# Cross-attention in a decoder layer: joint 64x64 query and key projections, values computed before the loop

### What is the reference?

```python
x = _layernorm(x + attn(x, Wq, Wk, Wv, Wo))
x = _layernorm(x + xattn(x, ctx_2048, ...))
x = _layernorm(x + ffn(x, ...))          # 8 experts, top 2, and a shared one

def xattn(x, c, Wq, bq, Wk, bk, Wv, bv, Wo, bo):
    proj = lambda inp, W, b: einsum('oc,bct->bot', W, inp) + b[None, :, None]
    q = rotary(split_heads(proj(x, Wq, bq)))     # t * cos + rot(t) * sin
    k = rotary(split_heads(proj(c, Wk, bk)))
    v = split_heads(proj(c, Wv, bv))
    p = softmax(einsum('bhtc,bhsc->bhts', q, k) / sqrt(8))
    return proj(merge(einsum('bhts,bhsc->bhtc', p, v)), Wo, bo)
```

### Which lines change?

Queries and keys of a pair are projected together: each 128x128 product becomes two 64x64 ones, and the context is loaded with the two sequences of a pair in exchanged halves, so that the query products use the diagonal quarters of the array and the key products the other two. Queries go to bank 0, keys to bank 1. The values of all pairs are projected ahead of the loop, in two calls behind the last self-attention steps, copied by ScalarE to `vraw` and spread by GpSimd into `vst` pair by pair. The first cross-attention step now follows the last self-attention step. The first scores use three banks. The maxima are turned by four products with a float32r identity into two groups of four rows, in banks 0 and 1 by turns, and sent in one transfer instead of two. In the loop the bias of the queries is added by ScalarE and their rotation factors multiplied by GpSimd; the keys stay on VectorE. The weight split of the experts on GpSimd is spread over more steps, and transposes, sums and residual rows move to other places within a step.

```diff
-        nmax = sb("nmax", [P, 2, 2, XH])
-        mrow = sb("mrow", [XH, 2, D], F32R)
+        nmax = sb("nmax", [P, 2, 2, XH], F32R)
+        ident_r = sb("ident_r", [P, P], F32R)
+        mrow = sb("mrow", [XH // 2, 2, 2, D], F32R)
...
-            steps(a_step, 7, NPAIR)
+            for i in range(2):
+                a_step(i + 7, i + 7)
+                x_values(i)
+            a_step(NPAIR + 1, NPAIR + 1)
             x_step(-1, -1)
-            a_step(NPAIR + 1, NPAIR + 1)
             steps(x_step, 0, B)
...
+        def s1_bank(g):
+            return 2 + g % NS1
+
+        def h_bank(m):
+            return 0 if m < B else 4
+
+        NS1 = 3
...
-            sp.dma_start(cx[:], I["ctx"].rearrange("(n p) d -> p n d", p=P)).then_inc(ld_ctx, 16)
+            for b in range(2):
+                sp.dma_start(cx[C * b:C * b + C], I["ctx"].rearrange("(n b p) d -> b p n d", b=2, p=C)[1 - b]).then_inc(ld_ctx, 16)
...
             def max_rows(b):
                 sp.wait_ge(x_mte, done(b))
-                for e in range(2):
-                    sp.dma_start(qs[59 + 4 * e::64, b % NSLOT].bitcast(F32),
-                                 mrow[4 * e:4 * e + 4, b % 2, :].bitcast(F32)
-                                 ).then_inc(x_mrow[b % NSLOT], 16)
+                sp.dma_start(qs[59:72:4, b % NSLOT].rearrange("p g q -> p (g q)").bitcast(F32),
+                             mrow[:, b % 2].rearrange("p g q -> p (g q)").bitcast(F32)).then_inc(x_mrow[b % NSLOT], 16)
...
             def rotated(n, w):
-                pool.wait_ge(x_ropes, done(2 * n + w))
+                pool.wait_ge(x_rope[w], done(n))
+                if w == 0 and n >= 2:
+                    both = rope[:, w].rearrange("p r q -> p (r q)")
+                    link(g.tensor_tensor(both, both, con[:, CAT["cos"][0]:CAT["sin"][1]], ALU.mult))
...
+            def spread_values(n):
+                pool.wait_ge(x_ve, n // 2 + 1)
+                wait_free(pool, x_pv, 8 * n + 7, 16)
+                for b in range(2):
+                    last = g.tensor_copy(vst[:, n % 2, :, b, 16:].rearrange("p c (h r) -> p c h r", r=48)[:, :, :, 0:XD],
+                                         vraw[:, n, :, 1 - b].rearrange("p c (h d) -> p c h d", d=XD))
+                last.then_inc(x_vst, 1)
...
+            def biased(n, r):
+
+                sc.wait_ge(x_pq, done(2 * n + 1))
+                wait_free(sc, x_roped, 2 * n, 2)
+                last = a.activation(rope[:, 0, r], bank[:, 0, D * r:D * r + D], ACT.Identity, bias=xbp[:, r:r + 1])
+                if r:
+                    last.then_inc(x_rope[0], 1)
...
-                    if m >= -1 and t in (5, 7) and k % 2 and valid(k, m, 5):
-                        rotate(pair_of(m, k, 5), (t - 5) // 2, (0, 4)[(t - 5) // 2])
+                    if m >= -1 and t == 5 and k % 2 and valid(k, m, 5):
+                        rotate(pair_of(m, k, 5), 1, 1)
...
-                for c in range(2):
-                    last = nc.tensor.transpose(bank[0:XH, 0, P * c:P * c + P], nmax[:, b % 2, c, :], K("ident"))
+                for gr in range(2):
+                    for c in range(2):
+                        last = mm(bank[0:XH // 2, b % 2, D * gr + P * c:D * gr + P * c + P], nmax[:, b % 2, c, 4 * gr:4 * gr + 4], ident_r[:],
+                                  start=True, stop=True, skip_group_check=True)
                 last.then_inc(x_mt, 1)
...
+            def projection(n, w, r, at):
+
+                for b in range(2):
+                    rows, o = slice(C * b, C * b + C), C * (b if w == 0 else 1 - b)
+                    last = mm(bank[o:o + C, at, D * r:D * r + D], xwp[rows, 2 * w + r, rows], (x_sb, cx)[w][rows, n, :],
+                              start=True, stop=True, skip_group_check=True)
+                last.then_inc((x_pq, x_pk)[w], 1)
+
+            def x_values(i):
+                if i == 0:
+                    pe.wait_ge(x_rope[1], 2)
+                    pe.wait_ge(a_vbd, done(NPAIR - 1))
+                for j in range(2):
+                    wait_free(pe, x_ve, 2 * i + j, 2)
+                    for n in range(4 * i + 2 * j, 4 * i + 2 * j + 2):
+                        for c in range(2):
+                            at = D * (n % 2) + P * c
+                            last = mm(bank[:, 6 + j, at:at + P], cx[:, n, P * c:P * c + P], xw[:, 4, :], start=True, stop=True,
+                                      skip_group_check=True)
+                    last.then_inc(x_v, 1)
...
+                for r in range(2):
+                    projection(n, 0, r, 0)
+                    projection(n, 1, r, 1)
...
-                        wait_free(pe, x_max, 8 * b + t, 2)
-                        mm(bank[:, 2 + t % 2, :], qs[r, b % NSLOT, gr, P * c:P * c + P],
+                        wait_free(pe, x_max, 8 * b + t, NS1)
+                        if 8 * b + t == 2:
+                            pe.wait_ge(a_sum, done(NPAIR - 1))
+                        mm(bank[:, s1_bank(8 * b + t), :], qs[r, b % NSLOT, gr, P * c:P * c + P],
```

More of the change, by code:

```diff
@@ L183, in build @@
         w_hi = sb("w_hi", [P, NE + 1, 4 * F + D], F32R)
+        scopeV = ctx.enter_context(ExitStack())
+        vraw = scopeV.enter_context(nc.sbuf_tensor("vraw", [P, NPAIR, 2, 2, C], F32))
+        scopeV.close()
         hT = sb("hT", [P, 2, 2, NTOK], F32R)
@@ L362, in max_rows @@
                 sp.wait_ge(x_mte, done(b))
-                for e in range(2):
-                    sp.dma_start(qs[59 + 4 * e::64, b % NSLOT].bitcast(F32),
-                                 mrow[4 * e:4 * e + 4, b % 2, :].bitcast(F32)
-                                 ).then_inc(x_mrow[b % NSLOT], 16)
+                sp.dma_start(qs[59:72:4, b % NSLOT].rearrange("p g q -> p (g q)").bitcast(F32),
+                             mrow[:, b % 2].rearrange("p g q -> p (g q)").bitcast(F32)).then_inc(x_mrow[b % NSLOT], 16)
             def x_step(m, k):
-                loads = k % 2 and valid(k, m, 3)
-                if loads:
+                if valid(k, m, 0):
+                    max_rows(m)
+                if k % 2 and valid(k, m, 3):
                     n = pair_of(m, k, 3)
@@ L474, in norm_factors @@
                 g.tensor_tensor(xst[:, u, 3:5], xst[:, u, 0:2], q.to_broadcast((P, 2)), ALU.mult).then_inc(x_st, 1)
+            def x_values(i):
+                if i:
+                    spread_values(0)
+            def spread_values(n):
[5 more added lines that the diff above has]
+                last.then_inc(x_vst, 1)
             def x_step(m, k):
+                if m > 0 and k % 2 and valid(k, m, 1):
+                    spread_values(pair_of(m, k, 1))
                 if m >= -1 and k % 2 and valid(k, m, 5):
@@ L482, in x_step @@
                     low_part(pair_of(m, k, 4), 1)
[L483 to L487, removed]
+                if m >= 0 and m % 2 == 0 and m < B:
+                    split_weights(m // 2)
+                if m == B - 2:
+                    split_weights(NE)
                 if k % 2 == 0 and valid(k, m, -6):
@@ L572, in evac_m @@
                     wait_mrow(sc, b - 2)
-                a.copy(mrow[:, b % 2, :], bank[0:XH, 0, 0:D]).then_inc(x_mte, 1)
+                a.copy(mrow[:, b % 2].rearrange("p g q -> p (g q)"), bank[0:XH // 2, b % 2, :]).then_inc(x_mte, 1)
             def high_part(n, w):
@@ L596, in x_step, with x_values @@
                         gathered_values(m - 2)
-                    if t == 2 and valid(k, m, 0):
+                    if t == 1 and valid(k, m, 0):
                         evac_m(m)
-                    if t == 0 and k % 2 and valid(k, m, -5):
-                        transposed_values(pair_of(m, k, -5), 4)
+                    if t == 4 and k % 2 == 0 and valid(k, m, -4):
+                        transposed_values(pair_of(m, k, -4), h_bank(m))
                     if m >= 0 and t in (0, 1) and k % 2 == 0 and valid(k, m, 4):
                         high_part(pair_of(m, k, 4), t)
-                    if t == 4 and k % 2 and valid(k, m, -7):
+                    if m >= -1 and t in (4, 5) and k % 2 and valid(k, m, 5):
+                        biased(pair_of(m, k, 5), t - 4)
+                    if t == 7 and k % 2 and valid(k, m, -7):
                         scaled(pair_of(m, k, -7))
-                    if t == 4 and k % 2 == 0 and valid(k, m, -8):
-                        h_high(pair_of(m, k, -8), 4)
+                    if t == 0 and k % 2 and valid(k, m, -9):
+                        h_high(pair_of(m, k, -9), 0)
                     fill(m, t)
[L608 to L615, removed]
+            def x_values(i):
+                for j in range(2):
+                    n = 4 * i + 2 * j
+                    sc.wait_ge(x_v, done(2 * i + j))
+                    a.copy(vraw[:, n:n + 2].rearrange("p n c b d -> p (n c b d)"), bank[:, 6 + j, :]).then_inc(x_ve, 1)
+            def biased(n, r):
[4 more added lines that the diff above has]
+                    last.then_inc(x_rope[0], 1)
             def gathered_values(b):
```

(135 more changed lines are left out.)

28 lines of the change are left out of this document (12 added, 16 removed).

### What does the profiler show before the change?

How to read it: one execution, slowest core, us unless ns; L and a number is a source line. 1 busy time by engine, 2 the same in 40 slices (tenths; PEclk the granted TensorE clock), 3 DMA queues, 4 the chain that set the end, 5 groups by cost and what they waited for, 6 DMA issues and landing times.

```text
span 305.7 us, 6241 instructions
## 1 busy us (share of the span) xinstructions
PE 282.3 (92%) x2262; PEld 191.1 (63%) x2262; DVE 208.7 (68%) x455; ACT 150.6 (49%) x325; POOL 131.5 (43%) x207
## 2 busy tenths in 40 slices
PE   2997979996689999999999999999999999999993
PEld 1446867883345555555555545555577888888992
DVE  6426768776674879697988988755485654578544
ACT  1115546660115767676776777766564423232331
POOL 8067247854185675756464612130264051033004
PEclk9997999999855999999999999999999999999998
DMA  6928600134112131313232320000043100412102
GB/s 234 364 64 252 237 2 1 73 106 160 45 72 86 38 140 53 141 54 139 54 138 55 127 67 1 5 3 1 13 148 85 36 0 5 150 56 104 36 0 70
DMA packets 19666, 26.10 MB, mean 85 GB/s; under 512 B 3284, under 2 KB 13956, under 8 KB 19636
## 3 DMA queue, kind: packets, MB, share of 16 engines
q1 hardware_dynamic: 19636, 25.71, 26.0%
HBM read 20.11 MB, written 5.42 MB: 84 GB/s over the span
## 4 chain that ended last, share of the span: by engine, by line
PE 66%; DVE 12%; POOL 9%; issue 7%; DMA 2%; ACT 2%; SPq 0%; POOLq 0%; DVEq 0%; ACTq 0%
PE bank L1061 7%; PE bank L1215 7%; PE bank L1278 7%; PE bank L1225 6%; PE bank L1151 6%; PE bank L973 5%; DVE b_nmax L782 5%; PE bank L1161 4%; PE bank L1077 4%; PE bank L998 3%; PE bank L988 3%; POOL b_w_lo L505 2%; PE bank L1013 2%; PE bank L1024 2%; PE bank L1038 2%
## 5 line engine op out<-in xcount | busy, mean ns | idle before, releaser
L782 DVE TENSOR_REDUCE b_nmax<-bank 128x2 f32<-128x512 f32 x128 | 83.1, 686 | 22.1 <-PE bank L1151 21.9
L593 ACT ACTIVATE b_px<-bank 128x512 f32<-128x512 f32 x128 | 74.8, 599 | 43.5 <-PE bank L1161 43.2
L1151 PE MATMUL bank<-b_kmx,b_qs 64*128 64x512 f32 x128 | 54.2, 494 | 4.1 <-DVE b_nmax L782 2.2
L1161 PE MATMUL bank<-b_qs,b_kmx 64*128 64x256 f32 x256 | 53.1, 327 | 0.5 <-DMA b_qs<-b_mrow 0.5
L1061 PE MATMUL bank<-b_px,b_vst 128*32 128x256 f32 x512 | 41.3, 395 | 0.0
L1151 PEld LDWEIGHTS bank<-b_kmx,b_qs 64*128 64x128 f32 x128 | 24.3, 195 | 25.8 <-DVE b_nmax L782 14.4
L1161 PEld LDWEIGHTS bank<-b_qs,b_kmx 64*128 64x128 f32 x256 | 34.6, 192 | 3.7 <-issue 1.9
L427 POOL TENSOR_TENSOR b_xst<-b_mv,b_half 128x1 f32<-128x1 f32 x16 | 3.4, 212 | 62.1 <-DVE b_mv L727 62.1
L1278 PE MATMUL bank<-b_w_hi,b_kmx 128*128 128x256 f32 x144 | 27.1, 286 | 0.0
L451 POOL TENSOR_TENSOR b_roped<-b_rope 128x256 f32<-128x256 f32 x16 | 11.6, 726 | 33.4 <-DVE b_rope L771 33.4
L669 ACT CAST b_kmx<-b_hilo 128x512 fp32r<-128x512 f32 (+1 forms) x20 | 11.5, 577 | 25.8 <-DVE b_hilo L855 25.8
(11 more groups left out here) (138 smaller groups left out, 553.5 us busy)
## 6 DMA issues: line engine op xcount, KB each, us to landing
xscr<-b_hilo SPq DMA_DIRECT2D x8, 512.0 KB, 2.9
b_cx<-wrows SPq DMA_DIRECT2D x16, 256.0 KB, 3.3
b_qs<-xscr SPq DMA_DIRECT2D x24, 128.0 KB, 2.7
b_kmx<-xscr SPq DMA_DIRECT2D x48, 64.0 KB, 2.5
w_raw<-in_wgu SPq DMA_DIRECT2D x9, 256.0 KB, 4.2
w_raw<-in_wdn SPq DMA_DIRECT2D x9, 128.0 KB, 4.3
a_xT<-in_xT SPq DMA_DIRECT2D x2, 512.0 KB, 5.5
b_x<-in_x SPq DMA_DIRECT2D x1, 1024.0 KB, 10.5
```

Of the source, the lines that this page charges most:

```text
L593: a.activation(px[:, tb // 4, S2_HEAD[tb % 4]].rearrange("p c q -> p (c q)"), bank[:, 5 + tb % 2, :], ACT.Exp, scale=float(XD) ** -0.5).th ...
L782: v.tensor_reduce(nmax[:, (k + 1) % 2, c, 2 * hp + gr::4], bank[:, 2 + t % 2, :].rearrange("p (h k) -> p h k", h=2), AX.X, ALU.max, negate ...
L1151: mm(bank[:, 2 + t % 2, :], qs[r, b % NSLOT, gr, P * c:P * c + P], kmx[r, b % NSLOT, gr].rearrange("p e k -> p (e k)"), start=True, stop=T ...
L1161: last = mm(bank[:, 5 + tb % 2, D * c:D * c + D], kmx[r, s, gr, j % 2, P * c:P * c + P], qs[r, s, gr, :], start=True, stop=True, skip_grou ...
```

### What were the times without the change?

| what | before |
|---|---|
| time, median of 3 runs | 307.56 us (306.75 to 307.99) |
| the profiled execution, its own time | 307.55 us |
| its span in the profile | 305.7 us |
| TensorE busy | 282.3 us (92%) |
| VectorE busy | 208.7 us (68%) |
| ScalarE busy | 150.6 us (49%) |
| GpSimd busy | 131.5 us (43%) |
| share of TensorE in the chain that ended last | 66% |
| mean granted TensorE clock | 0.962 |

### What was predicted before the run?

TensorE was taken to set the pace of cross-attention, until VectorE takes over at an estimated 13 to 14 us a pair. Terms -7 - 5.7 + 4 - 3.4 + 3 + 1.5, about -7.6: 300.0 us, range 293.0 to 304.5.

### What happened to the run time?

The edit saved 4.2% of the run time.

| what | before | after |
|---|---|---|
| time, median | 307.51 us (306.75 to 307.99) | 294.65 us (294.31 to 295.28) |
| ratio after to before | | 0.9581, 95% interval 0.9556 to 0.9605 |
| span of the profiled execution | 305.7 us | 292.5 us |
| mean granted TensorE clock | 0.962 | 0.981 |

What follows compares the result with a forecast made beforehand.

Steps and rivals of the forecast that it cites:

- The projections: Queries and keys of six pairs inside the cross-attention loop: 64x64 products instead of two 1.13 us projections, about -7 us.
- The values: The values' product, 0.71 us for each of eight pairs, leaves the cross-attention loop: -5.7 us.
- The values ahead of the loop: The values' product comes back before the loop at up to 5.7 us, partly filling TensorE waits: +4 us.
- The last self-attention step: Starting the loop after it removes its 2.35 us wait and half of its 2.05 us at halved clock: -3.4 us.
- The maxima's products: Four products instead of two transposes in each of 16 steps, up to +0.4 us each: counted +3 us.
- Waits to be uncovered: TensorE's shorter steps uncover waits on VectorE and on the longer chain of query rotation: +1.5 us.
- The third score bank: Three banks for the first scores: the prediction's sum has no term for it.
- The rotation off VectorE: VectorE loses one rotation in two, 0.87 us a pair, staying below TensorE; no term in the sum.
- The clock: Granted TensorE clock of 0.69 around the last self-attention step: nothing counted for its return.
- The slow end of the forecast: Maxima cost 6.4 us, values return whole, stalls of 1.5 us in eight pairs: about 311 us; slower, chance 0.08.

### Why was the prediction right, and where its steps missed?

The main cause is TensorE's time in the cross-attention loop. Between the turning of the row maxima in step 2 and in step 15 (below: the maxima of a step) the kernel went from 100.30 to 91.97 us, 8.3 of the 13.2 us that the profiled span lost. With full 128x128 products, a second values' product in the loop and two score banks put back together, that stretch took 101.28 us, and the whole kernel 308.78 against 307.34 us for the kernel before on the same chip. The prediction's mechanism, that TensorE sets the pace and what leaves it shortens the pair, held in that stretch; several sizes did not.

- **The projections, forecast at -7 us for six pairs, 1.17 each.** Nearly right. Separate projections took 1.06 us each from start to the next start, the joint one 1.02: 1.10 a pair. Most is the 64x64 form: with four 128x128 products at the same place a pair became 0.87 to 0.90 us longer. The remaining 0.2 is reading of the timeline, not a run of its own.
- **The values, forecast at -5.7 us for eight pairs, 0.71 each.** Over-sized. A second values' product in the loop cost 0.43 us each, so eight are an estimated 3.4 us. The 0.71 was the duration of a group of pipelined products, which overlaps with the groups beside it; from its start to the next group's it was 0.55 us.
- **The values ahead of the loop, forecast at +4 us.** Over-sized. From the last pair's transposes in self-attention to the first scores of the loop 5.96 us became 9.56, 3.6 more, but 0.96 of that is the last output product of self-attention, which now stands there: 2.6 are left.
- **The last self-attention step, forecast at -3.4 us for its wait and half of its product.** The wait of 2.35 us is gone, and the product takes 1.03 us instead of 2.05, so both came as forecast; what they saved is not settled, as TensorE now waits 2.2 us for VectorE's maxima there and before 1.3. From the first scores to the maxima of step 0, 12.09 us became 7.16, or 8.12 with the moved product, 4.0 less. But in that stretch the run with full products took 0.9 us more than the kernel after, the one with two score banks 1.0 and the one with the rotation early on VectorE 0.8, which leaves an estimated 1.3 for the step itself.
- **The maxima's products, forecast at +3 us for four instead of two.** This step failed most. Four float32r products with 4 columns of weights took 0.40 us, two float32 transposes 0.38: 0.02 us a step, an estimated 0.3 us in 16 at most. The forecast had priced by the number of products, without a row for one of the new kind.
- **Waits to be uncovered, forecast at +1.5 us.** They didn't come: TensorE's idle time in the stretch fell from 1.87 to 0.37 us.
- **The third score bank, priced at nothing.** A missed term: with two banks the stretch took 94.20 us, 2.2 more, and TensorE idled 2.04 us in it. So the bank is also why the waits above stayed away.
- **The rotation off VectorE, taken to be neutral.** Nearly right in the stretch: with the rotation back on VectorE early in the step it took 92.30 us, 0.3 more. At the start of the loop, where VectorE is busy 6.72 of 7.16 us, it was worth 0.8 us. Put last in the step, the rotation made the rest of the loop, from the maxima of step 4 on, 3.1 us longer, since TensorE waited for it ahead of the maxima and ScalarE held up the exponentials; early in the step it cost 0.7 there.
- **The clock, counted at nothing.** The steps from the maxima of step 0 to those of step 2 ran at a mean granted clock of 0.64 for 18.03 us before and of 0.66 for 15.06 us after. That stretch gave 2.97 us; by these clocks an estimated 6.5 and 5.1 us were lost in it, so up to 1.4 us is the clock's. In self-attention, from its first scores to the last pair's transposes, 45.62 us became 43.19; the granted clock from about 22 to 35 us was 0.87 before and 1.00 after. The variant with full products, whose work up to there is that of the kernel after, showed 0.87 as well and took 45.26 us, so most of this part is not the change's. Ahead of it the kernel after took 1.29 us more.

That the range held is partly luck, as these misses partly cancelled: the maxima, the waits that didn't come, the third bank and the values ahead of the loop (an estimated 2.7, 1.5, 2.2 and 1.4 us) are most of what the time lies under the forecast by, and the values' 2.3 us too much in the loop stands against them. The slow end of the forecast doesn't add up either: over 300.0 us, its 3.4 for the maxima, 1.7 for the values and 10.5 for the stalls come to about 316 us, not 311.

The Trainium skill's page "TensorEngine Tiling (Array Packing)", section Tiling Modes, says that the array splits into four independent 64x64 tiles that can load weights and multiply in parallel. The trace agrees: the products of queries and keys start 0.01 us apart, and with eight 64x64 products the next scores begin 1.02 us after the first start, with four full ones 1.93 us.

### What carries over to other kernels?

Two block-diagonal products can share the array if one of them gets its blocks on the other diagonal; here loading one operand with its halves exchanged was enough, and it took 0.9 us from every 15.4 us pair because TensorE was full. Price a group of pipelined products from its start to the next group's start, not by its duration, and price a new kind of instruction by a row of its own kind, or give it a wide bound. When work moves to an engine with room, look at what stands behind it in that engine's order and which bank it holds: the same rotation cost 0.7 us in one place and 3.1 in another, over the same steps.

### What did the runs show of the hardware that was not expected?

A float32r product with 4 columns of weights and 128 moving columns took about half the time of a float32 transpose with 8 columns and the same length: four took 0.40 us, two transposes 0.38. And the granted clock dips at places that differ from run to run of programs that are alike up to there: from 22 to 35 us it was 1.00 in the run with two score banks and 0.87 in the run with full products, though the instructions up to there are the same in both; these dips, not the edits, make up part of each run's total.
